# Gates from first tokens ahead of the last two networks, and tree routing in feature-major form, in a two-layer network

### Which function is being tuned?

```python
# layer 1: mixture of networks, 8 linear-attention blocks, mixture of networks, trees
s0, s1, s2 = dense(x, share[0]), dense(x, share[1]), dense(x, share[2])
expert_out = out_a * wa + out_b * wb            # two of four typed networks per sequence
gi = concat([expert_out[:, 0], s0[:, 0], s1[:, 0], s2[:, 0]])   # first token of each sequence
g = softmax(relu(gi @ gate_w1) @ gate_w2)
out = expert_out * g[:, 0] + s0 * g[:, 1] + s1 * g[:, 2] + s2 * g[:, 3]
x = x + linear_attention_blocks(out)            # 8 blocks
# cond2: the same with one of three typed networks per sequence and two shared ones
# trees q, k, v: depth 4, 15 nodes, 16 leaves
for _ in range(4):
    cur = 2 * cur + 1 + (dot(x, node_w[cur]) + node_b[cur] >= 0)
leaf = cur - 15
y = leaf_mlp[leaf](x)                           # 128 -> 64 -> 128, relu, biases
x = x + softmax(q @ k.T * scale) @ v
```

### Which lines change?

It has three parts.

**Gates one network early.** The typed networks now come first, the shared ones last: `lead` typed networks, `late` the last but one, `last` the last. VectorE copies the first tokens of all 32 sequences to `gx`; behind the second hidden chunk TensorE computes the hidden layer of the last two networks for these tokens alone with plain float32 matmuls from the unsplit weights (`first_hidden`, 8 matmuls of 32 columns), and behind the fourth their outputs (`first_output`, 8). When network `late` has begun, all first tokens are known: `gate_hidden` and `gate_logits` follow, the logits by weights `gate2w` that hold each gate's column 128 times, so that they come out on all partitions for all 32 sequences at once. VectorE's `gates` makes the softmax; `gated` multiplies the finished networks, `share` the last two as they finish. Behind the last output only one product and one sum per half are left. The fillers and the broadcast matmuls go.

**Entry of the layers.** No filler; half 0's `cf` is turned before the first projection, half 1's behind half 0's projections (`entered`).

**Feature-major routing.** One score matmul per half with the node vectors as weights (48 x 512), the bias added in the comparison; a constant matrix `path` with 1 and -1 for each node on a leaf's path counts the decisions that agree (96 x 512), and a comparison with the leaf's goal count gives the one-hot directly. The leaf number of tree `t` is computed behind `leaf_hidden(t)`, not for all trees in advance. The fillers before it go from 8 and 16 to 4. Node turn and constants move ahead of stage g, their loads get a semaphore of their own, `ld_n`.

The diff, cut to its core:

```diff
@@ SyncE
-            load_ffns("L1_cond_share_wi", "L1_cond_share_wo", L1S, 0, "ld_e")
-            load_ffns("L1_cond_expert_wi", "L1_cond_expert_wo", L1E, L1S, "ld_e")
+            load_ffns("L1_cond_expert_wi", "L1_cond_expert_wo", L1E, 0, "ld_e")
+            load_ffns("L1_cond_share_wi", "L1_cond_share_wo", L1S, L1E, "ld_e")
...
+            load(kc[:, K_GOAL:K_END], konst[:, K_GOAL:K_END], "ld_n")
@@ VectorE
+                    V.tensor_copy(gx[:, h * HB:(h + 1) * HB], by_batch(ps[h][:, bank, :])[:, :, 0]).then_inc(S_[k + "_gx"], 1)
...
+                def gates():
+                    logits = ps[0][:, 2, B:B + m * B].rearrange("p (j b) -> p j b", j=m)
+                    ge = gexp[:, 0:m, :]
+                    dve.wait_ge(S_[k + "_g2"], 1)
+                    own.link(V.tensor_reduce(gsm[:, 0, :], logits.rearrange("p j b -> p b j"), AX_X, ALU.max))
+                    V.tensor_tensor(ge, logits, gsm[:, 0:1, :].to_broadcast([P, m, B]), ALU.subtract
+                                    ).then_inc(S_[k + "_gl"], 1)
+                    dve.wait_ge(S_[k + "_ge"], 1)
...
+                def gated(h):
+                    for j in range(m - 2):
+                        g = shares if j == 0 else j - 1
+                        own.step(V.tensor_tensor(by_batch(z(h, g)), by_batch(z(h, g)), gate(h, j), ALU.mult))
+                    own.sync()
+                    for j in range(1, m - 2):
+                        own.link(V.tensor_tensor(z(h, shares), z(h, shares), z(h, j - 1), ALU.add))
+                def share(h, f):
+                    dve.wait_ge(S_[k + "_acc"], 2 * f + h + 1)
+                    own.link(V.tensor_tensor(by_batch(z(h, shares - 1)), by_batch(ps[h][:, 2 + f % 2, :]), gate(h, f - lead + 1),
+                                             ALU.mult))
...
-                    if c == 0 and f > shares:
-                        weigh(f - 1 - shares)
+                    if c == 0 and 0 < f <= lead:
+                        weigh(f - 1)
+                    if (f, c) == (late, 2):
+                        gates()
+                    if (f, c) == (late, 3):
+                        for h in HALVES:
+                            gated(h)
+                    if (f, c) == (last, 0):
+                        for h in HALVES:
+                            share(h, late)
+                            own.link(V.tensor_tensor(z(h, shares), z(h, shares), z(h, shares - 1), ALU.add))
                 for h in HALVES:
...
+                    share(h, last)
+                    V.tensor_tensor(cf[:, h], z(h, shares), z(h, shares - 1), ALU.add).then_inc(S_[k + "_out"], 1)
...
+                V.tensor_scalar(dec[:, h], ps[h][0:TREES * LEAVES, 3, :], node_bias[:, 0:1], 0.0, ALU.add, ALU.is_ge
+                                ).then_inc(S_["h_dec"], 1)
...
+                V.tensor_scalar(selb[:, h], ps[h][0:TREES * QUAD, 2, :], kc[0:TREES * QUAD, K_GOAL:K_GOAL + 1], None,
+                                ALU.is_equal).then_inc(S_["h_stb"], 1)
@@ TensorE
+                def first_hidden():
+                    pe.wait_ge(S_[k + "_gx"], 2)
+                    for e in range(2):
+                        for c in range(FC):
+                            ins = T.matmul(ps[e][:, 3, c * B:(c + 1) * B], arena[:, late + e, 0, c * P:(c + 1) * P], gx[:, :],
+                                           start=True, stop=True)
...
+                def gate_hidden():
+                    pe.wait_ge(S_[k + "_sum"], 2)
+                    if shares > 2:
+                        pe.wait_ge(S_[k + "_accc"], 2 * (shares - 2))
+                    pe.wait_ge(S_[k + "_p2c"], 2)
...
                 for n in range(len(items) + 1):
                     if n < len(items):
                         hidden(n)
+                    if n == 1:
+                        first_hidden()
+                    if n == 3:
+                        first_output()
+                    if n == late * FC + 2:
+                        gate_logits()
                     if n >= 1:
+                        if n == FC + 1:
+                            pe.wait_ge(S_[k + "_p2c"], 2)
                         output(n - 1)
+                    if n == late * FC + 1:
+                        gate_hidden()
-            for h in HALVES:
-                keep_warm(12, ps[0][:, 1, :])
+            def entered(h):
                 pe.wait_ge(S_["e_out"], h + 1)
                 turn(ps[h][:, 3, :], [cf[:, h][:, tok(h, i)] for i in range(TILES)], "f_ft")
...
+            keep_warm(4, ps[0][:, 1, :])
             for h in HALVES:
                 pe.wait_ge(S_["g_out"], h + 1)
...
+                T.matmul(ps[h][0:TREES * LEAVES, 3, :], node_t[:, :], cf[:, h], start=True, stop=True
+                         ).then_inc(S_["h_sc"], 1)
+            for h in HALVES:
+                pe.wait_ge(S_["h_dec"], h + 1)
+                T.matmul(ps[h][0:TREES * QUAD, 2, :], path[:, :], dec[:, h], start=True, stop=True
+                         ).then_inc(S_["h_cnt"], 1)
```

More of the change, by code:

```diff
@@ L56 @@
 R_END0 = R_L0V + 1
-PREP = {"cols0": 1, "watt": 2, "rope": 3, "bat": 4, "cols": 5, "coef": 6, "node": 7}
+PREP = {"cols0": 1, "watt": 2, "rope": 3, "bat": 4, "cols": 5, "coef": 6, "node": 7, "path": 8}
 CROSS = ((0, 0), (0, 1), (1, 0))
@@ L99, in shape_constants @@
         k[:, K_VMASK + f] = p // QUAD == (f % QUAD) // HD
+    k[:, K_GOAL] = LEAVES
+    depth = LEAVES.bit_length() - 1
+    for t in range(TREES):
+        for leaf in range(LEAVES):
+            turns = [leaf >> (depth - 1 - n) & 1 for n in range(depth)]
+            node = 0
+            for right in turns:
+                k[t * LEAVES + node, K_PATH + t * QUAD + leaf] = 1.0 if right else -1.0
+                node = 2 * node + 1 + right
+            k[t * QUAD + leaf, K_GOAL] = sum(turns)
     return k
@@ L744, in _ @@
             gelu_f(last, 1)
+            nc.scalar.preload_act_table_set("natural_log_exp_and_others")
+            act.wait_ge(S_["p_mm"], PREP["node"])
+            copy(node_t[:, :], ps[0][:, 0, 0:TREES * LEAVES], "p_mmc")
+            act.wait_ge(S_["ld_n"], 16 * (1 + 3 * TREES))
+            copy(path[:, :], kc[0:TREES * LEAVES, K_PATH:K_END], "p_mmc")
             for h in HALVES:
@@ L749, in _, with leaf_number @@
             experts("g", L2S + TYPES, L2S)
-            act.wait_ge(S_["p_mm"], PREP["node"])
-            copy(node_t[:, :], ps[1][:, 1, 0:TREES * LEAVES], "p_mmc")
-            for h in HALVES:
-                act.wait_ge(S_["h_st"], h + 1)
-                copy(selt[:, h], ps[h][0:TREES * QUAD, 3, :], "h_stc")
-            for t in range(TREES):
+            def leaf_number(t):
                 for h in HALVES:
                     act.wait_ge(S_["h_lb"], 2 * t + h + 1)
-                    copy(z(h, 12 + t), ps[h][:, t, :], "h_lbc")
+                    copy(z(h, 12 + t), ps[h][:, 3, :], "h_lbc")
             for n in range(TREES * LFC):
@@ L1007, in experts @@
[L1007 to L1021 removed]
+                    if n == 0:
+                        V.tensor_copy(gate2w[:, 0:m, :], spread(second[:, 0:m], P)).then_inc(S_[k + "_gw"], 1)
@@ L1150, in _ @@
+            for h in HALVES:
+                dve.wait_ge(S_["h_stb"], h + 1)
+                V.tensor_copy(selt[:, h], selb[:, h]).then_inc(S_["h_stc"], 1)
             for n in range(TREES * LFC):
@@ L1540, in segment @@
                     project(l, a, sa, 2)
+                    if isinstance(l, int) and l == 0 and m is None:
+                        entered(1)
                 if m is not None:
```

238 lines of the change are left out of this document (107 added, 131 removed).

### What did one profiled run look like?

The page is one execution under the profiler, slowest core; times in us unless marked ns, Lnnn a source line. Parts: engine busy times, 40 slices in busy tenths (PEclk is TensorE's granted clock), DMA queues, the critical chain, the costliest instruction groups (busy, mean ns, idle before and its releaser), DMA issues.

```text
span 753.0 us, 9757 instructions
## 1 busy us (share of the span) xinstructions
PE 676.7 (90%) x3427; PEld 456.7 (61%) x3427; DVE 440.8 (59%) x1036; ACT 315.5 (42%) x501; POOL 113.4 (15%) x93
## 2 busy tenths in 40 slices
PE   9976999899996699999999999999859998899996
PEld 5656577688773355555555555555547875565595
DVE  5579332545767466666666666666645577353344
ACT  3054103354423455555555555555515541244341
POOL 0120130033100011111111111111141271000000
PEclk9599879999998799999999999999978996699997
DMA  3011667000030001010000101010000000000000
GB/s 82 27 46 44 181 177 160 1 1 0 1 126 14 0 1 42 1 43 2 28 14 13 29 3 39 0 42 0 1 0 1 0 1 1 0 1 0 1 0 29
DMA packets 43498, 21.74 MB, mean 29 GB/s; under 512 B 14399, under 2 KB 40571, under 8 KB 43464
## 3 DMA queue, kind: packets, MB, share of 16 engines
q1 hardware_dynamic: 43464, 21.28, 10.5%
HBM read 20.68 MB, written 0.52 MB: 28 GB/s over the span
## 4 chain that ended last, share of the span: by engine, by line
PE 49%; issue 29%; DVE 14%; POOL 5%; ACT 2%; POOLq 0%; DVEq 0%
PE ps L1408 8%; PE ps L1423 8%; POOL rstd L488 5%; PE ps L1626 5%; PE ps L1198 4%; PE ps L1642 4%; PE ps L1648 2%; PE ps L1191 2%; PE ps L1244 2%; PE ps L1338 1%; DVE z L987 1%; PE ps L1365 1%; PE ps L1505 1%; PE ps L1325 1%; PE ps L1517 1%
## 5 line engine op out<-in xcount | busy, mean ns | idle before, releaser
L1198 PE MATMUL ps<-filler 128*128 128x512 bf16 x380 | 101.0, 409 | 1.5 <-POOL filler L476 0.9
L488 POOL TENSOR_TENSOR rstd<-rv,minus_half 128x4 f32<-128x4 f32 x34 | 46.8, 1377 | 345.8 <-DVE rv L817 345.8
L997 DVE SCALAR_TENSOR_TENSOR zr<-ps,zr 128x512 fp32r<-128x512 f32 x96 | 65.1, 690 | 53.5 <-ACT zr L652 53.2
L652 ACT ACTIVATE zr<-ps 128x512 fp32r<-128x512 f32 x96 | 57.4, 598 | 68.0 <-PE ps L1408 63.8
L1517 PE MATMUL ps<-wl,z 128*128 128x128 f32 x512 | 67.9, 282 | 5.4 <-ACT z L707 5.4
L1505 PE MATMUL ps<-cf,wl 128*128 128x512 f32 x128 | 62.7, 612 | 7.0 <-ACT cf L564 7.0
L1517 PEld LDWEIGHTS ps<-wl,z 128*128 128x128 f32 x512 | 60.7, 192 | 12.0 <-ACT z L707 8.2
L1155 DVE SCALAR_TENSOR_TENSOR z<-z,kc 128x512 f32<-128x512 f32 x48 | 34.7, 751 | 49.3 <-ACT z L767 49.3
L1198 PEld LDWEIGHTS ps<-filler 128*128 128x128 bf16 x380 | 38.8, 104 | 40.5 <-issue 9.9
L1408 PE MATMUL ps<-zr 128*128 128x512 f32 x192 | 61.8, 404 | 0.9 <-DVE zr L973 0.9
L1423 PE MATMUL ps<-zr 128*128 128x512 f32 x192 | 59.4, 391 | 2.0 <-DVE zr L997 2.0
(11 more groups left out here) (253 smaller groups left out, 1163.3 us busy)
## 6 DMA issues: line engine op xcount, KB each, us to landing
wl<-in_L_attn_W SPq DMA_DIRECT2D x16, 256.0 KB
big<-in_L_cond_weight SPq DMA_DIRECT2D x32, 64.0 KB, 1.8
arena<-in_L_cond_expert_wi SPq DMA_DIRECT2D x1, 1024.0 KB, 9.2
arena<-in_L_cond_expert_wo SPq DMA_DIRECT2D x4, 256.0 KB, 6.4
big<-in_L_ffn_q_w SPq DMA_DIRECT2D x2, 512.0 KB
big<-in_L_ffn_k_w SPq DMA_DIRECT2D x2, 512.0 KB
tree_v<-in_L_ffn_v_w SPq DMA_DIRECT2D x2, 512.0 KB
arena<-in_L_cond_share_wi SPq DMA_DIRECT2D x1, 768.0 KB, 5.4
```

The lines of the kernel that those rows point to most:

```text
L488: nc.gpsimd.tensor_tensor(rstd[:, half, :], rv[:, half, :], minus_half[:, :], ALU.pow).then_inc(S_["rstd"], 1)
L652: nc.scalar.activation(hidden_part(h, n, 0), ps[h][:, n % 2, :], ACT.Relu).then_inc(S_[k + "_hi"], 1)
L997: V.scalar_tensor_tensor(hidden_part(h, n, 1), ps[h][:, n % 2, :], 0.0, hidden_part(h, n, 0), ALU.max, ALU.subtract).then_inc(S_[k + "_lo" ...
L1198: T.matmul(bank, filler[:, :].to_broadcast([P, P]), filler[:, :].to_broadcast([P, HT]), start=True, stop=True)
```

### What were the times without the change?

| quantity | value |
|---|---|
| runs shown | 760.80, 756.50, 760.48 us; median 760.48 us |
| the profiled execution | 754.89 us, its span 753.0 us |
| TensorE matmul, busy | 676.7 us, 90% of the span, 3427 records |
| VectorE, busy | 440.8 us, 59% |
| ScalarE, busy | 315.5 us, 42% |
| POOL, busy | 113.4 us, 15% |
| mean granted TensorE clock | 0.929 of full speed |

### Did it help?

Run time went down by 2.7%.

The changed kernel takes 738.17 us (median of 4 runs, 736.44 to 740.39), the kernel before 758.66 us beside it (4 runs): a ratio of 0.973, 95% interval 0.969 to 0.978. The forecast was 741 us, its range 732 to 752. By these medians the gain is 20.5 us. The profiled execution of after took 736.44 us, 18.45 us less than that of before; the sum had 19.3.

What follows compares the result with a forecast made beforehand. TensorE was taken to bound both expert stages, with low-clock tails behind each. Gains less added work, 16.1 - 12.2 = 3.9 and 25.1 - 9.7 = 15.4, gave 19.3 us off the 760.48 median: 741 us, range 732 to 752.

Steps and rivals of the forecast that it cites:

- Tail 1: Last first-stage expert matmul to the layers' first projection: from 17.5 to about 1.4 us, gain 16.1 us.
- Small matmuls: First-token and gate matmuls added on TensorE's path in the expert stages: 7.3 and 6.5 us at 0.13 us a record.
- Collided adds: First stage: three `weigh` adds meet a POOL weight split, 1.16 us wait each, one already there before: +2.3 us.
- `gated` and `share`: VectorE's gate work delays rests TensorE needs: +1.1 and +1.5 us in the first stage, 0 and +1.2 in the second.
- Gate step: Second stage: the gate matmuls wait for the sum of a `weigh` slowed by POOL's split: +2.0 us.
- the first rival: Clock lost at the gate steps, then regained: 5 to 6 us more, 747 us; chance 0.17.
- Tail 2: Last second-stage expert matmul to first tree output matmul: from 36.3 to 10.5 us, between 9.0 and 13.
- Edits at nothing: Copies, gates' ScalarE work, table move, node turn, loads: priced at nothing; uncovered, 0.3 us per copy, 0.5 for node turn.
- Less waiting: Rival: VectorE catches up during the small matmuls and the clock holds through the tree's entry: 735 us; chance 0.12.
- VectorE as the bound: Rival: VectorE bounds the late items, seven events cost 1.9 us more each, 13 us together: 754 us; chance 0.07.
- Gates late: Rival: softmax chain still open at the last network, most of the first tail returns, some 16 us: 757; chance 0.03.
- the lasting half clock: Rival: clock falls at the gate step and is not regained in the same stage: up to 774 us; chance 0.03.

Runs made afterwards that it cites:

- the entry run: Changed kernel with twelve fillers put back ahead of half 0's turn at the layers' entry: 739.39 us, ratio 0.975.
- the early tree splits: On top of the late splits, POOL's three tree-weight splits moved ahead, behind networks 1 and 2 of the second stage: 725.79 us, ratio 0.957.
- The doubling: Changed kernel with both first-token steps (first hidden, first output) run twice in both stages: 753.02 us, ratio 0.993.
- the late splits: Changed kernel with one more POOL wait: splits of networks 2 and over wait until the weighing of network f-2 is done: 730.7 us, ratio 0.964.
- the fillers in it: Changed kernel with 8 filler matmuls ahead of the wait at the second stage's gate step: 736.4 us, ratio 0.974.
- the gates-alone run: Changed kernel with the token-major tree routing put back, with its 8 and 16 fillers; early gates and new entry stay: 751.16 us, ratio 0.990.
- routing alone: Kernel before with only the feature-major tree routing added; gates and layers' entry as before: 750.16 us, ratio 0.989.

### Why was the prediction right, point by point?

- **Tail 1**, forecast 17.5 to 1.4 us: 1.39. Half 1's turn lies under a wait of 2.27 us, as said, and the fillers left out are missed by nobody (the entry run).
- **Small matmuls**, 7.3 and 6.5 us at 0.13 us a record: 1.71 + 1.70 + 1.69 + 0.81 = 5.9 us in stage 1 for 56 records, 0.106 each, and 1.70 + 1.71 + 1.51 + 1.12 = 6.0 in stage 2, its last at half clock. The lower of the two prices of the earlier trace rows was right. That TensorE's path carries them whole is shown by the early tree splits: with no wait left, stage 2 takes 62.52 us, 5.5 more than the 56.98 for which TensorE was busy in before. The doubling has the clock on top.
- **Collided adds**, +2.3 us: the three waits are 3.38 us, less the 1.16 of before 2.2. Their full price is higher: without them the first stage is 4.34 us shorter at the same clock (early tree splits). That the two engines hold each other up, and not VectorE's queue, is shown by the late splits.
- **`gated` and `share`**, +2.6 us in stage 1: 0.69 + 1.06 = 1.75. In stage 2 +1.2: no wait at all, but for a reason I did not have, the slow TensorE; at full clock beside POOL's tree splits they are 0.46 and 1.10, and with these moved ahead nothing.
- **Gate step**, +2.0 us: 1.77. Here the first rival came true in part, with a chance of 0.17: the clock fell behind this wait and was regained. It cost 3.2 us, of which the lost share waits gave 1.6 back. That it takes the wait is shown by the fillers in it and by the late splits: without the wait the clock holds, with the same small matmuls behind it. The wait alone is not enough: 2.10 us ahead of 512-column matmuls left the clock at 1.00 (late splits). In the gates-alone run the same wait of 1.77 us was followed by 3.4 us at 0.50 (613.80 to 617.20), so the price differs between executions. The sum was 9.7 us for stage 2; it grew by 11.25.
- **Tail 2**, forecast 10.5 us within 9.0 to 13: 8.72, under the lower bound. The step that was mis-sized is half 1's `cf`, put at T2 + 2.9 for a collision with POOL's split of half 0; it was there at T2 + 2.1 (635.80). The last product reads PSUM and took 0.68 us, and the last sum started 0.12 us ahead of POOL's difference, kept its 0.69 us, and POOL's was the one to wait (1.69 us, 1.28 for half 1). And the clock was 1.00 throughout, where I had mixed in some half clock.
- **Edits at nothing**: the node turn, priced at 0.5 us if not hidden, is not hidden: 0.45 us.
- **The sum.** Stage 1 gave 5.4 us (3.9 forecast), stage 2 17.0 (15.4), 16.5 with the node turn. Some 1.1 us of stage 1 is chance: before began it at a mean clock of 0.73 over 4 us (138.21 to 142.21), after at 1.00 (an estimate, 0.27 of 4 us). The 3.5 us that went in stretches ahead of the first stage and in the layers, without the node turn, brought the profiled executions back to 18.5, near the 19.3. So it is luck that the total is closer than its terms are.
- **The other rivals.** Less waiting (735) holds in part: tail 2 and `gated` were cheaper. VectorE as the bound shows in stage 2 alone, where TensorE is at full clock and POOL's tree splits beside it: 2.10 and 1.23 us in the late splits, 1.2 counted. Gates late and the lasting half clock did not come.

The rule of the Trainium skill that I weighed (TensorE: Matmul & The Clock Gate, What's actually happening) said that the gate follows how busy the engine was. At the gate step the trace agrees, 0.50 behind a wait of 1.77 us and 1.00 with that wait filled; in the doubling it does not if busy time is meant, since TensorE was busy for 4.00 of 4.00 us with small matmuls from 150.93 us on and the clock fell. Nor does busy time tell the gate step from the late splits: TensorE was busy for 8.23 of the 10 us up to the fall (603.00 to 613.00), and for 6.67 of 10 in the late splits (618.00 to 628.00), where the clock stayed at 1.00.

What stays open: the other 0.9 us of the layers, and why the same entry to the first stage begins at clock 1.00 in one execution and 0.50 in another. The layers are longer than before's in the profiles of all other kernels, by 1.1 to 2.2 us where they have no fillers of their own, routing alone included (333.08 us, with before's entry). From the first projection to the layers' first turn of `xn`, the normalised tokens, all ten runs take 15.03 to 15.05 us, as after does (231.81 to 246.84, mean clock 0.69), and before took 14.64 (234.65 to 249.29, 0.78). So this part does not come from the new entry, and before's one profile may be the odd one. No run tests either question.

### What carries over to other kernels?

Where a change moves work of one engine to another place, look at what a third engine does there: here POOL's weight splits, free in themselves, made VectorE's SBUF adds three times as long, and one more wait on POOL gained 1% on top of the change. Price a wait on TensorE by what its clock does behind it, too, above all where small matmuls follow, and expect two edits at one tail to be worth more together than apart where the first keeps the clock up for the second. A stall removed at full clock uncovers the next one: fillers alone won 1.1 of 3.2 us as long as VectorE's collisions stood behind.

### What was not expected of the hardware?

- Behind a wait of 1.77 us followed by twelve records of 16 columns the clock was 0.50 for 6.3 us (3.4 us in another run); behind waits of 1.04 to 1.17 us in the same stages, and of 2.10 us in the late splits, all ahead of 512-column matmuls, it stayed up.
- Sixteen records of 32 columns in a dense stage (1.70 us) left the clock at full; in or right behind three of the four places with thirty-two in a row (3.5 to 4.1 us) it fell to half, without any wait.
- Beside POOL's 2.4 to 2.7 us differences that had started first, VectorE operations with both operands in SBUF waited (0.69 us became 2.18, a 128 x 96 product's 0.26 became 1.95), and those that read PSUM did not (0.68). Where VectorE's started first, POOL's difference took 1.69 us in place of 1.28.
